# Products of zeros among the tile sums of a graph network, and a second product that comes sooner

**Profile.** One profiled execution on the slowest core, in us unless ns is written; L12 is line 12 of the kernel. 1 busy time (PEld: TensorE's weight loads), 2 busy tenths in 40 slices (PEclk: granted clock), 3 DMA queues, 4 the chain that ended last, 5 costly groups with the idle time before them and its releaser, 6 DMA issues.

```text
span 10585.9 us, 165462 instructions
## 1 busy us (share of the span) xinstructions
PE 6127.1 (58%) x52011; PEld 5016.2 (47%) x52012; DVE 5995.8 (57%) x15503; ACT 4392.4 (41%) x11219; POOL 7072.0 (67%) x6237
## 2 busy tenths in 40 slices
PE   1111111111118878878877777776667876665888
PEld 0000000000007767767766665554545665554887
DVE  6665656566536666656657773332224443336998
ACT  0000000000016656656558885555545555554443
POOL 4888888888847766656666665666765665764555
PEclk5555555555559999989989998887877887887999
DMA  3111111111129999999999999999999999995898
GB/s 104 45 36 32 36 32 35 30 38 30 38 87 267 268 265 274 273 263 267 268 266 253 253 258 255 270 271 265 274 269 258 262 262 263 273 254 165 228 228 201
DMA packets 1204184, 2041.44 MB, mean 193 GB/s; under 512 B 428484, under 2 KB 892843, under 8 KB 1197182
## 3 DMA queue, kind: packets, MB, share of 16 engines
q1 hardware_dynamic: 878942, 1116.44, 41.6%
q10 hardware_dynamic: 126656, 689.26, 18.1%
q0 software_dynamic: 197728, 225.04, 9.8%
HBM read 1246.37 MB, written 783.67 MB: 192 GB/s over the span
## 4 chain that ended last, share of the span: by engine, by line
DMA 26%; POOL 22%; PE 16%; DVE 13%; issue 9%; ACT 7%; DVEq 4%; SPq 1%; ACTq 0%; POOLq 0%
POOL slots L828 22%; DMA bounce<-work 14%; DMA work<-bounce 12%; PE ps_pair L995 5%; ACT work L1222 4%; PE ps_agg L1012 3%; DVE hs L1692 2%; DVE work L1701 2%; PE ps_agg L1009 2%; DVE agg_sb L1733 2%; DVEq L1708 1%; ACT L1248 1%; DVEq L1690 1%; PE ps_gate L1072 1%; DVE work L1715 1%
## 5 line engine op out<-in xcount | busy, mean ns | idle before, releaser
L844 POOL DMA_INDIRECT work<-node_rows,work x4410 | 4643.3, 1053 | 2688.7 <-issue 1474.1
L1222 ACT ACTIVATE work<-ps_pair 120x384 bf16<-120x384 f32 x7344 | 3353.3, 488 | 1638.5 <-PE ps_pair L995 1085.2
L995 PE MATMUL ps_pair<-rows_now,work 128*128 128x192 bf16 x14688 | 2607.1, 266 | 937.5 <-ACT work L1222 529.8
L828 POOL DMA_INDIRECT slots<-work x1764 | 2371.6, 1344 | 620.0 <-issue 537.5
L995 PEld LDWEIGHTS ps_pair<-rows_now,work 128*128 128x128 fp8e4 x14688 | 1263.9, 103 | 1482.1 <-issue 1358.3
L923 PE MATMUL ps_agg<-hs,above 128*128 128x384 bf16 x882 | 260.8, 483 | 1640.6 <-DVE hs L1525 1640.6
L1206 ACT ACTIVATE work<-ps_agg 128x384 bf16<-128x384 f32 x98 | 48.1, 491 | 2730.7 <-PE ps_agg L923 2730.7
L1012 PE MATMUL ps_agg<-work 120*128 120x192 bf16 x6272 | 956.3, 285 | 289.9 <-DMA work<-bounce 284.8
L1682 DVE TENSOR_TENSOR work<-iota_bf,dl_all 120x2048 bf16<-120x2048 bf16 x882 | 1074.9, 1219 | 31.4 <-DMA rows_now<-node_rows 16.9
L1009 PE MATMUL ps_agg<-work 120*128 120x192 bf16 (+1 forms) x6272 | 846.5, 260 | 216.3 <-DMA work<-bounce 203.0
L923 PEld LDWEIGHTS ps_agg<-hs,above 128*128 128x128 bf16 x882 | 118.1, 139 | 1767.2 <-DVE hs L1525 1645.3
(11 more groups left out here) (309 smaller groups left out, 10296.2 us busy)
## 6 DMA issues: line engine op xcount, KB each, us to landing
bounce<-work ACTq DMA_DIRECT2D x918, 727.5 KB
work<-bounce SPq DMA_DIRECT2D x882, 727.5 KB
work<-src_onehots SPq DMA_DIRECT2D x918, 256.0 KB
work<-node_rows,work POOLq DMA_INDIRECT x4410
work<-lo_rows SPq DMA_DIRECT2D x17, 2880.0 KB, 9.1
node_rows<-stage SPq DMA_DIRECT2D x686, 48.0 KB
rows_now<-node_rows SPq DMA_DIRECT2D x42, 768.0 KB, 12.0
slots<-work POOLq DMA_INDIRECT x1764
```

The source lines that it names most:

```text
L828: pool.indirect_dma_start(out=slots.ap(), out_offset=bass.IndirectOffsetOnAxis(ap=addr[par][:, t, n:n + 1], axis=0), in_=win[par][t][:, n, ...
L844: pool.indirect_dma_start(out=ring[:, at.slot3() * LB + b, 0:3 * H], out_offset=None, in_=table_of(at.p), in_offset=bass.IndirectOffsetOnA ...
L995: last = mm(bank[:, a * 3 * H:(a + 1) * 3 * H], oh[s.buf()][:, 2 * m + a, :], rows_now[:, s.chunk() * CHUNK + 2 * m + a, :], start=a == 0, ...
L1222: a_(raw[s.raw()][0:ROWS, m // 2, 2 * (m % 2):2 * (m % 2) + 2, 0:3 * H], ps_pair[m % 2][0:ROWS, 0:6 * H].rearrange("p (b f) -> p b f", b=2 ...
```

**Old kernel.**

| what | value |
|---|---|
| time, median of three runs | 10586.81 us (10562.84 to 10596.61) |
| the profiled execution | 10587.8 us, span 10585.9 us |
| TensorE matmul, busy | 6127.1 us (58%) |
| VectorE, busy | 5995.8 us (57%) |
| ScalarE, busy | 4392.4 us (41%) |
| GpSimd, busy | 7072.0 us (67%) |
| mean granted clock of TensorE | 0.791 |
| transfers | 2041.44 MB, mean 193 GB/s |

**Computes.**

```python
x = layernorm(x + gated(x, src, dst, edge_type))    # 4 steps: typed segment sum, then a GRU cell
x = layernorm(x + gin(x, src, dst))                 # 2 convolutions, each with a network of two layers
x = layernorm(x + gcn(x, src, dst))                 # segment sum with degree norms, relu, batch norm
x = layernorm(x + sage(x, src, dst, edge_weight))   # weighted segment sum over the degree, two products

def gin_conv(x, src, dst, Wa, ba, Wb, bb):
    agg = segment_sum(x[src], dst)
    h = relu((x + agg) @ Wa + ba)
    return h @ Wb + bb
```

**Patch.**

`keep_awake` adds n products whose weights are all zero (`zeros_b`) to the tile's accumulator: they read 192 columns of the destination one-hots and add nothing to the sums. `AWAKE` holds n for each of the eight places of a tile, for each pass: one at every second place in passes 0 to 3 (4 a tile), two at every place in passes 4 to 7 (16 a tile), and none in pass 8. `second_product`, which does work in passes 4, 6 and 7 only, moves from behind the fourth left-over batch to ahead of the seventh pair, except in GCN (p = 7), where it stays.

```diff
+AWAKE = [(0, 1, 0, 1, 0, 1, 0, 1)] * 4 + [(2,) * 8] * 4 + [(0,) * 8]
...
+        def keep_awake(at, n):
+
+            for _ in range(n):
+                mm(ps_agg[at.half()][:, 0:3 * H], zeros_b[0:ROWS, :], doh_one[at.half()][0:ROWS, 0:3 * H],
+                   start=False, stop=False)
...
+            awake = AWAKE[at.p]
             sum_pair(0)
             grid(at, 0, 4)
+            keep_awake(at, awake[0])
             sum_pair(1)
             grid(at, 4, 8)
+            keep_awake(at, awake[1])
             if prev is not None:
                 turn_sums(prev)
             sum_pair(2)
             grid(at, 8, 12)
+            keep_awake(at, awake[2])
             sum_pair(3)
             grid(at, 12, 16)
+            keep_awake(at, awake[3])
             if prev is not None:
                 first_product(prev)
             sum_pair(4)
             left_over_batch(at, 0)
+            keep_awake(at, awake[4])
             sum_pair(5)
             left_over_batch(at, 1)
+            keep_awake(at, awake[5])
+            if prev is not None and at.p != P_GCN:
+                second_product(prev)
             sum_pair(6)
             left_over_batch(at, 2)
+            keep_awake(at, awake[6])
             sum_pair(7)
             left_over_batch(at, 3)
-            if prev is not None:
+            keep_awake(at, awake[7])
+            if prev is not None and at.p == P_GCN:
                 second_product(prev)
             left_over_batch(at, 4)
```

**After the run.** The edit hardly moved the run time (+0.15%).

The changed kernel takes 10602.44 us (median of 41 runs) against 10585.76 us (42 runs) for the kernel before. The ratio is 1.0015, with a 95% interval of 1.001 to 1.0021: about 17 us slower, within 0.3%. The profiled execution has a span of 10611.9 us, 26 us above that of before.

What follows compares the result with a forecast made beforehand. Transfers were taken to set the pace in the passes of the change. Some 30 us won in the seventh pass and perhaps 20 us elsewhere, with 5 us lost to added work, gave 10587 - 45 = 10542 us, range 10460 to 10640 us.

Steps and rivals of the forecast that it cites:

- The second product's wait goes: Networks' passes: ScalarE waits 111.8 us in all for the second product, and most of that was to go.
- The clock rises: Passes of the change: products of zeros fill TensorE's pauses, and the granted clock rises from 0.82 toward 0.93.
- The risen clock shortens the passes: Passes of the change: at the higher clock the 40 products of a tile lose about 0.8 us.
- the half microsecond a tile: Passes of the change: TensorE's work grows by about half a microsecond a tile, in its pauses.
- The transfers' rest can be won back: Some 30 us from the seventh pass, perhaps 20 us at turns of passes and in the first four.
- Added work in TensorE's pauses costs 5 us: Whole kernel: the added products fall in pauses of TensorE, and 5 us are lost to them.

**Why the prediction was wrong.**

The forecast was 10542 us, 45 us faster. The kernel became about 17 us slower. It goes nine times over 98 tiles. The fifth to the eighth of these passes hold 16 products of zeros a tile, and the second product has its new place in the fifth and the seventh.

- **Main cause: the products of zeros cost what the second product's new place had gained, and more.** With the place alone the kernel took 10549.4 us, a ratio of 0.998, some 21 us faster. With the products added it is 1.0015. The difference of the two ratios, 0.0035, is about 37 us. The products alone, with the second product in its old place, gave 1.0017, some 18 us. The two halves do not simply add up. With the second product in its old place the profiles show no cost of the products in passes five to seven together (2393.6 us with them, 2400.8 us without) and 19 us in the eighth. In its new place they show 2348 and 2353 us for passes five to seven without products and 2391 and 2401 us with them: there the products take back the time that the new place had freed.
- **The second product's wait goes: right.** ScalarE's wait for it fell from 111.8 to 18.7 us between 6700 and 8900 us. With the place alone, the fifth pass went from 809 to 794 us and the seventh from 821 to 805 us.
- **The clock rises: right, and near in size.** From 0.82 toward 0.93 was forecast. In the fifth to eighth passes it went from 0.79-0.83 to 0.86-0.92. The Trainium skill's page "TensorE: Matmul & The Clock Gate" (Part 1) gives the spacing of matmuls as columns over 1.2 GHz, or over 2.4 GHz and 2.5 ns more. The trace agrees: sums of 192 columns follow one another by 0.16 us at the low level and by 0.083 us at the high one.
- **The risen clock shortens the passes: this step failed.** With products of zeros alone the seventh pass had a clock of 0.92 against 0.82 and took 827 us against 821. What the clock returned was spent on the products: TensorE's matmul time rose by 313.8 us over the whole kernel, although each sum of passes five to eight fell from 285 to 264 ns. In those four passes it rose from 2298 to 2519 us, 0.56 us a tile, so the half microsecond a tile that had been forecast was right.
- **The transfers' rest can be won back: this step failed too.** Some 30 us were expected of it in the seventh pass and 20 us at the turns of passes and in the first four. The seventh pass's DMA share did rise from 0.93 to 0.96, but its rate only from 259 to 262 GB/s, and the pass gained 11 us. The first four passes together took 3.4 us more. The part that did the work in the seventh was the new place, which alone brought 16 us, and not the clock.
- **Added work in TensorE's pauses costs 5 us: the term that was mis-sized most.** The half microsecond a tile was taken to lie in TensorE's pauses, as if a pass whose DMA engines are 0.97 to 0.99 busy could not be delayed by TensorE. The eighth pass (DMA share 0.97 between its tiles) takes 864 to 869 us in three profiles without products of zeros and 880 to 886 us in three with 16 of 192 columns a tile. The fifth, with the second product in its new place, takes 790 and 794 us without them and 809 and 815 us with them.

The chain of waits of the eighth pass fits this: it goes through TensorE as well as through the transfers. Kernel before, 8811 to 9510 us, then the changed kernel, 8819 to 9537 us:

```profile
by line: DMA bounce<-work 37.4%; DMA work<-bounce 29.0%; PE ps_agg L1012 9.3%; PE ps_pair L995 7.7%; ACT work L1222 6.8%; PE ps_gate L1081 2.7%; issue 2.4%; DVE o L1815 1.2%; SPq L659 1.1%; PE ps_agg L1032 1.1%; ACT hs L1255 1.0%; SPq L669 
```

```profile
by line: DMA bounce<-work 31.9%; DMA work<-bounce 21.4%; PE ps_agg L1013 9.9%; PE ps_pair L996 7.8%; ACT work L1240 6.5%; PE ps_agg L1022 6.4%; issue 4.4%; PE ps_gate L1088 2.7%; DVE o L1833 1.6%; ACT hs L1273 1.4%; DMA work<-node_rows,work
```

The transfers' share falls from 66 to 53%, and the products of zeros (L1022) hold 6.4% of a chain that became 19 us longer. The shares scatter more than the length: with the products in the eighth pass alone, the chain over 716 us has 62% of transfers and 5.0% of products.

A test that took transfers away does not show this cost. With half of the buffer's bytes left out, the kernel before took 9925.7 us and the change 9983.3 us, 58 us more, of which 33 us fall in the eighth pass. But there GpSimd's gathers of left-over rows set the pace in both kernels, at 0.3 us from one to the next, and the 33 us are the gathers' own time: the mean of one rose from 1002 to 1070 ns. All gathers of over 1.05 us, 57 in the kernel before and 159 in the change, started while an operation of VectorE ran; those that started with VectorE idle took 944 ns in both.

What stays open is how the cost splits between TensorE's time and its instructions. Six products of 512 columns a tile instead of sixteen of 192 gave a ratio of 1.0021, with three pauses for instructions (1.9 us) ahead of the eighth pass's turn where the change has 17 (22.1 us). So the cost is there without these pauses. Products of one column instead of 192 gave 1.0015, without any rise of the clock (0.791). They were cheaper but not cheap: each kept its weight load, all together they held 906.1 us of matmul time against 1489.7 us, and the pauses stayed, 14 for 21.1 us. Cheaper products also give less clock back, and a balance of the two would fit; no run separates them.

How the cost splits between the eighth pass and those ahead of it is open too. Profiles give the eighth 16 us, while the timed runs with products of zeros in that pass alone have the ratio of those with none (0.998 both, with intervals of 0.001 to either side).

**What to carry to other kernels.**

A DMA share near one does not mean that an engine's added work is free: where transfers and engines wait for each other in turn, the chain passes through both, and its rows name the engine's work on it. A higher granted clock is a gain only if the existing work that it speeds up lies on that chain and is worth more than what was added to raise it; measure the clock and the passes' lengths, not the clock alone. A run that takes a limit away can hand the pace to a third engine: look who is never idle in it before reading a cost from it. When a change has two halves that act in different stages, time each half by itself: here the half without the products of zeros is the faster kernel (0.998 against 1.0015).

**What the runs showed of the hardware.**

- TensorE can stand still for its instructions. In the eighth pass of the change it did so 18 times for 24.7 us, with all pauses but one ending 2.4 to 2.9 us after a fetch had begun. The kernel before, with 40 instruction packets there instead of 53, did it once (2.9 us).
- The granted clock was 0.791 with 7,840 products of one column and 0.819 with as many of 192 columns; the time was the same in both, a ratio of 1.0015.
- A product of one column is far from free. Its matmul record lasts 171 ns on average against 257 ns for one of 192 columns, and its weight load 110 ns against 103 ns. In the eighth pass the next instruction starts 27 ns behind it at the high level of the clock and 72 ns at the low one, against 82 and 160 ns.
- A gather of GpSimd that starts while VectorE makes one-hots is held back, and one that started ahead of it is not. With half of the bytes, in the eighth pass, gathers that started in the first 0.2 us of VectorE's 1.2 us operation (L1704, 120x2048) took 1.9 us on average, those that started 0.6 to 0.8 us into it 1.4 us, and those with VectorE idle 0.94 us.
- A pass with unchanged instructions can differ by 22 us between two profiles (the sixth: 770.8 and 748.4 us), and by 14 us when all that ran ahead of it was the same too (748.4 and 762.5 us).
